# A fused attention and two-expert layer on eight cores: first keys loaded in parts, paced weight casts, shared PSUM banks, and twelve output rows computed inside the last head pair

## The chip, the cores and the metric

The kernel runs as one launch on the eight cores of one Trainium2 chip. Core c works on batch c//2 and takes half of its query rows. The time is the device time in microseconds (us) of the slowest core. A core has TensorE (PE, its weight loads shown apart as PEld), VectorE (DVE), ScalarE (ACT), GpSimd (POOL) and SyncE (SP), which only issues transfers here, and 16 DMA engines that the queues of SP, ACT and POOL share.

## The reference

The input is 4 batches of 4096 tokens of width 1024, normalised to `xn`. A core computes 2048 output rows, in 16 blocks ("rows" below) of 128: every second block of its batch.

```python
xn = layernorm(x)
q, k = rope(rmsnorm(split(xn @ Wq.T + bq))), rope(rmsnorm(split(xn @ Wk.T + bk)))   # 16 heads of 64
v = split(xn @ Wv.T + bv)
pattern = square(einsum('bqhd,bkhd->bhqk', q, k) / 64) * causal
s = xn + einsum('bhqk,bkhd->bqhd', pattern, v).reshape(B, S, D) @ Wo.T
logits = xn @ gate_w.T + gate_b              # 8 experts, the best two kept
gate = softmax(where(in_top2, logits, -inf))
moe = sum over e of gate_e * (xn @ expert_w[e] + expert_b[e])
out = x + s * silu(moe)
```

## The kernel before

**Projections.** Eight groups g of 512 tokens pass through PE: four K tiles, four Q tiles (the first four groups only, which are the core's own rows) and four V tiles each. K, Q and V go to DRAM as `ksp`, `qsp` and `vsp`. The router picks two experts per token; 39 tiles of 128 slots, sorted by expert, hold the tokens.

**Attention.** The work is cut into 320 groups b, each of two steps (128 keys against 512 queries for a pair of heads). There are eight head pairs w and four query groups qg, which need 8, 16, 24 and 32 steps, so a head pair takes 40 groups. In a group PE computes two steps of scores (`pe_scores`, L760, 4 matmuls), ACT squares each (L997), or DVE copies and squares it (L1336, L1338), and three groups later PE multiplies them with the values (`pe_av`, L777, 4 matmuls). After the last step of a unit (w, qg), `z` is copied out of PSUM (ACT L1016 or a line of DVE) and stored to `zsp`, since its place in SBUF is used again. Keys and values of head pair w come by `load_kv` (1 MB each) into one of two places.

**Experts.** `plan()` walks over the groups with a few costs per engine, decides who squares each step, and lays the "chunks" between the groups from `CH_FROM` = 92 to `CH_TO` = 278: a T chunk turns the gathered rows of a tile (L791), two H chunks multiply them by half an expert's columns (L805, 8 matmuls). The result is scaled by the gate (ACT L1010, DVE L1354) and added into `ysum` in DRAM by a scatter that accumulates (`add_rows`, POOL L1460). Three PSUM pairs serve the scores and one bank all chunks. The expert weights lie in SBUF as sixteen blocks `we`, which POOL loads and casts from float32 (`cast_block`, L1443): two during the projections, fourteen one behind the other when the projections have ended. The first H chunk waits for all sixteen. The registers that say which expert a tile has are read by `load_places` (L856), 19 tiles and then 20 at once.

**End.** After the last attention step the 16 output rows follow one another: the experts' bias (L896), `z @ Wo` (L909, 16 matmuls), three additions on DVE (L1433, L1362, L1367), the normalised row (ACT L1088), silu (L1092), the product (POOL L1574) and a last addition on POOL (L1578) or DVE; SP stores the row (L610).

Each engine runs its list in order. The lists wait for each other by semaphores, and an engine stands still while its next instruction waits. POOL and SP start their transfers within such lists too. At the end of the projections SP does this:

```python
            wait_projections(E)
            load_q(E, 0)
            load_kv(E, 0)
            for n in range(1, 4):
                load_q(E, n)
            load_kv(E, 1)
```

## Time and profile before

| | us |
|---|---|
| time, median of three runs | 1166.97 (1159.04 to 1224.8) |
| the profiled execution: its time | 1161.38 |
| its span on the slowest core (core 4) | 1159.7 |
| spans of the eight cores | 1151.7 to 1159.7 |

The mean granted clock of TensorE was 0.935 to 0.940 on all cores. The projections fill the span from 0 to 410.6 us, the first scores begin at 449.1, expert chunks lie between 607.3 and 1015.0, the last head pair begins behind them, and the output rows take the last 83.9 us. Views that cut the span into these stretches tell more than the shares of the whole.

### The profile page before, as it was taken

The numbers are of one execution on the slowest core, as the hardware profiler recorded it, in microseconds if no ns is written. First come the engines' busy times: TensorE is split into PE (matmuls) and PEld (weight loads), VectorE is DVE, ScalarE is ACT, GpSimd is POOL, SyncE is SP. The second block draws the span as 40 slices with busy tenths as digits, with TensorE's granted clock in tenths as the row PEclk, the third lists the DMA queues.
The fourth block names the chain that finished last, engine by engine and source line by source line (L and its number), as shares of the span: only waits on it lengthen the run. The fifth ranks groups of instructions, "written<-read, shape, count | busy, mean of one in ns | idle before, by whom it ended". The sixth has DMA issues, their size and how long they took to land.

```text
span 1159.7 us, 20457 instructions; the slowest of 8 cores (1151.7 to 1159.7 us)
## 1 busy us (share of the span) xinstructions
PE 922.6 (80%) x5784; PEld 359.6 (31%) x5784; DVE 725.3 (63%) x1090; ACT 643.3 (55%) x788; POOL 467.9 (40%) x366
## 2 busy tenths in 40 slices
PE   0829998999988913747789989987989989987896
PEld 0414444444433401212222323322233233222332
DVE  2548898898863503738776646554565656577486
ACT  2334646545524202757876667654766755788453
POOL 2225655555488940000004444342343434210398
PEclk9959999999998965979989999998999999999898
DMA  9982968727744379994035475573575575489575
GB/s 186 219 211 92 288 187 273 194 80 171 202 83 92 81 150 195 211 170 122 10 110 89 79 171 87 79 173 59 78 167 93 81 166 93 60 167 304 176 243 208
DMA packets 95703, 171.09 MB, mean 148 GB/s; under 512 B 15256, under 2 KB 51736, under 8 KB 91248
## 3 DMA queue, kind: packets, MB, share of 16 engines
q0 software_dynamic: 22256, 55.91, 30.8%
q1 hardware_dynamic: 68752, 104.71, 30.4%
q10 hardware_dynamic: 4592, 9.18, 2.6%
q8 instruction: 55, 0.90, 0.3%
q14 instruction: 48, 0.39, 0.1%
HBM read 128.09 MB, written 66.92 MB: 168 GB/s over the span
## 4 chain that ended last, share of the span: by engine, by line
PE 50%; DMA 11%; DVE 9%; SPq 9%; issue 8%; ACT 8%; POOL 4%; POOLq 0%; DVEq 0%; ACTq 0%
PE pbt L805 12%; PE p L644 9%; PE p L690 8%; PE p L760 8%; PE p L777 7%; ACT s_sb L997 5%; DMA zsp<-s_sb 4%; DMA s_sb<-qsp 3%; SPq L481 3%; PE p L909 2%; DVE s_we L1135 2%; DVE s_sb L1336 1%; POOL s_we L1574 1%; DMA s_we<-zsp 1%; SPq L526 1%
## 5 line engine op out<-in xcount | busy, mean ns | idle before, releaser
L997 ACT ACTIVATE s_sb<-p 128x1024 bf16<-128x1024 f32 (+3 forms) x420 | 370.4, 932 | 179.9 <-PE p L760 176.2
L760 PE MATMUL p<-s_sb 64*128 64x512 bf16 (+3 forms) x1280 | 204.0, 360 | 95.7 <-DMA s_sb<-vsp 39.9
L777 PE MATMUL p<-s_sb 128*64 128x512 bf16 (+3 forms) x1280 | 183.1, 367 | 16.8 <-ACT s_sb L1016 15.0
L644 PE MATMUL p<-s_we 128*128 128x512 bf16 x768 | 178.5, 388 | 7.7 <-DVE s_sb L1181 6.4
L805 PE MATMUL pbt<-s_we,s_sb 128*128 x624 | 162.5, 383 | 20.1 <-DVE s_sb L1349 10.7
L1336 DVE CAST s_sb<-p 128x1024 bf16<-128x1024 f32 x92 | 112.6, 1224 | 99.5 <-PE p L760 93.7
L1460 POOL DMA_INDIRECT ysum<-s_sb,s_sidx x52 | 82.1, 1579 | 163.9 <-ACT s_sb L1010 71.8
L1338 DVE TENSOR_TENSOR s_sb<-s_sb 128x1024 bf16<-128x1024 bf16 (+3 forms) x220 | 126.8, 576 | 23.3 <-DVE s_sb L1333 0.5
L760 PEld LDWEIGHTS p<-s_sb 64*128 64x128 bf16 x1280 | 58.2, 94 | 246.2 <-issue 240.7
L690 PE MATMUL p<-s_we 128*128 128x512 bf16 x512 | 124.7, 401 | 8.0 <-DVE s_we L1135 8.0
L1448 POOL DMA_INDIRECT s_sb<-xnrows,s_sidx x39 | 39.6, 1016 | 200.5 <-PE pbt L791 188.7
L1521 POOL TENSOR_TENSOR s_sb<-s_we 128x512 bf16<-128x512 f32 x64 | 80.4, 1277 | 79.2 <-DVE s_we L1135 78.5
L1328 DVE TENSOR_TENSOR s_sb<-p,s_masks 128x256 bf16<-128x256 f32 x128 | 53.9, 421 | 91.5 <-PE p L760 87.9
L1135 DVE SCALAR_TENSOR_TENSOR s_we<-p,s_bkT,s_we 128x512 f32<-128x512 f32 x128 | 87.4, 744 | 36.9 <-ACT s_sb L967 26.9
L644 PEld LDWEIGHTS p<-s_we 128*128 128x128 bf16 x768 | 74.2, 99 | 97.4 <-issue 17.6
L777 PEld LDWEIGHTS p<-s_sb 128*64 128x64 bf16 x1280 | 49.3, 109 | 114.8 <-issue 108.6
L805 PEld LDWEIGHTS pbt<-s_we,s_sb 128*128 128x128 bf16 x624 | 49.1, 97 | 110.7 <-issue 73.2
L1500 POOL TENSOR_TENSOR s_sb<-s_sb,s_rk 128x512 bf16<-128x512 f32 x64 | 67.4, 1071 | 38.5 <-DVE s_sb L1181 34.6
L967 ACT ACTIVATE s_sb<-p,s_bkT 128x512 bf16<-128x512 f32 x64 | 43.2, 685 | 53.3 <-PE p L644 48.7
L690 PEld LDWEIGHTS p<-s_we 128*128 128x128 bf16 x512 | 50.5, 102 | 69.0 <-issue 20.9
L1460 POOL DMA_INDIRECT ysum<-s_yst,s_sidx x26 | 41.2, 1585 | 72.2 <-ACT s_yst L1010 31.4
L947 ACT COPY s_we<-pbt 128x1024 bf16<-128x1024 bf16 x32 | 32.2, 1007 | 67.5 <-PE pbt L622 67.5
(117 smaller groups left out, 972.2 us busy)
## 6 DMA issues: line engine op xcount, KB each, us to landing
s_we<-x SPq DMA_DIRECT2D x48, 512.0 KB, 10.8
s_we<-we POOLq DMA_DIRECT2D x16, 1024.0 KB, 57.8
s_we<-rope SPq DMA_DIRECT2D x8, 1024.0 KB, 10.4
ksp<-s_sb SPq DMA_DIRECT2D x32, 256.0 KB, 8.8
vsp<-s_sb SPq DMA_DIRECT2D x16, 512.0 KB, 3.8
ysum<-s_sb ACTq DMA_DIRECT2D x4, 2048.0 KB, 23.8
s_sb<-ksp SPq DMA_DIRECT2D x8, 1024.0 KB, 8.1
s_sb<-vsp SPq DMA_DIRECT2D x8, 1024.0 KB, 11.7
```

Of the source, the lines that this page charges most:

```text
L644: mm = E.matmul(ptri[n % 3][:, eo * 512:(eo + 1) * 512], w[c // 4][:, c % 4 * D + ki * 128: c % 4 * D + ki * 128 + 128], xnT[g % 2][:, ki ...
L690: mm = E.matmul(ptri[n % 3][:, half * 512:(half + 1) * 512], xnT[g % 2][:, ki * 512 + r * 128: ki * 512 + r * 128 + 128], wv[half][:, ki * ...
L760: mm = E.matmul(ptri[k][:, u * 512 + off:(u + 1) * 512], kTw[w % 2][64 * u:64 * u + 64, kb * 128:(kb + 1) * 128], qT[n % 4][64 * u:64 * u ...
L777: mm = E.matmul(pz[64 * u:64 * u + 64, off:512], v_w[w % 2][:, kb * 128 + u * 64:kb * 128 + u * 64 + 64], pat[i % NPAT][:, u * 512 + off:( ...
L805: mm = E.matmul(pmo, xsT[k % 2][:, ki * 128:(ki + 1) * 128], we[half * KI + ki][:, bass.ds(te, 512)], start=(ki == 0), stop=(ki == KI - 1))
L997: E.activation(both_heads(pat[i % NPAT], off), both_heads(ptri[slot[i][0]][:, :], off), AF.Square).then_inc(s_act, 1)
L1135: E.scalar_tensor_tensor(tb[m % 2][:, 512 * j:512 * j + 512], ptri[n % 3][:, eo * 512:(eo + 1) * 512], b[:, 2 * q + eo:2 * q + eo + 1], ro ...
L1336: E.tensor_copy(P, S).then_inc(s_cpy, 1)
L1338: E.tensor_tensor(P, P, P, ALU.mult).then_inc(s_own, 1)
L1460: E.indirect_dma_start(out=y_d[half][:, :], out_offset=bass.IndirectOffsetOnAxis(ap=sidx[:, 2 * k:2 * k + 1], axis=0), in_=yst[(2 * k + ha ...
L1500: E.tensor_tensor(vst[j % 3].rearrange("p (w t u d) -> p w t u d", t=2, u=2, d=64) [:, 4 * half:4 * half + 4, rc % 2], vtmp[rc % 2][:, hal ...
L1521: E.tensor_tensor(to, T[eo], T[2 + eo], ALU.add).then_inc(s_add, 1)
```

## The change

- **Order in DRAM.** `wv` and the expert weights are laid out so that each run that a cast reads is 4 KB long, not 16 KB. Keys and values share one tensor `kvsp` whose parts hold what a query group adds; a later head pair comes in one transfer of 2 MB.
- **First head pair.** It is loaded in four parts (`load_first_kv`). SP issues parts 0 and 1 with the first queries in the first V tile of g = 7, part 2 in its second, and part 3 behind `wait_projections`. Query group qg of the first pair waits for part qg only.
- **Casts.** Two more blocks are cast in the late projections. The other twelve are issued one in every four groups from b = 2, each behind the scores of its group.
- **PSUM.** Seven banks serve scores and chunks alike; `plan()` picks the pair or the bank that comes free first. Six masked steps are squared by ACT and masked by POOL.
- **Chunks.** Experts lie at b = 60 to 250. Then come B chunks (the bias, 252 to 274, eight more later) and, at 289 to 319 within the last head pair, O chunks: `z @ Wo` for output rows 0 to 11 (two halves of eight matmuls).
- **Sums.** A tile's rows are stored plainly, one transfer of 512 KB per tile by SP (`store_rows`). From b = 250 on POOL issues the cast of Wo, the loads of z and x, and for each output row two gathers that add the rows of its two experts onto the bias (`gather_sum`). Zeroing `ysum` (four stores of 2 MB and two of 256 KB on ACT's queue) is gone.
- **Rows.** Twelve copies put x into `out` from b = 80 on. For rows 0 to 11 DVE evicts `z @ Wo` with the normalised row added, POOL multiplies by silu and adds the row to `out` by a transfer that accumulates (`pool_row`). Row k's eviction waits for the transfer of row k - 4. Rows 12 to 15 come after the last attention step, 12 to 14 with seven of eight head pairs computed ahead of the last z, and their last additions are shared by DVE and POOL in halves.
- **Registers.** `load_places` reads one tile's registers at a time.

POOL's list before, from the first gathers of expert rows (`xnrows`) at the end of the projections to the third:

```order
L1448 DMA s_sb<-xnrows,s_sidx 128x1024 [waits proj,rot,added,ld_slots,sums_zeroed,xn_stored0,xn_stored1,xn_stored2,xn_stored3]
L1448 DMA s_sb<-xnrows,s_sidx 128x1024
L1443 DMA s_we<-we 128x4096 x14
L1448 DMA s_sb<-xnrows,s_sidx 128x1024 [waits xs_turned]
```

Fourteen casts stand there in a row and wait for nothing. The same place after the change:

```order
L1655 DMA s_sb<-xnrows,s_sidx 128x1024
L1648 TENSOR_TENSOR s_sb<-s_sb,s_masks 128x2x128 [waits ld_masks,act_sq]
L1638 DMA s_we<-we 128x4x1024 [waits scores] x2
L1648 TENSOR_TENSOR s_sb<-s_sb,s_masks 128x2x128 [waits ld_masks,act_sq]
L1638 DMA s_we<-we 128x4x1024 [waits scores] x3
L1648 TENSOR_TENSOR s_sb<-s_sb,s_masks 128x2x128 [waits ld_masks,act_sq]
L1638 DMA s_we<-we 128x4x1024 [waits scores] x4
L1648 TENSOR_TENSOR s_sb<-s_sb,s_masks 128x2x128 [waits ld_masks,act_sq]
L1638 DMA s_we<-we 128x4x1024 [waits scores]
```

Twelve are left, each behind a step of attention, with the masks of POOL between them.

SP's list before, at the end of the projections (`scores` and `z_copied` are attention's own semaphores):

```order
L549 DMA ksp<-s_sb 256x1x512 [waits added] x4
L559 DMA vsp<-s_sb 128x8x256 [waits v_scaled] x2
L469 DMA s_sb<-qsp 128x512 [waits var,gate_T,routed,kq_stored0,xn_stored0,kq_stored1,xn_stored1,kq_stored2,xn_stored2,kq_stored3,xn_stored3,v_stored0,v_stored1,v_stored2]
L449 DMA s_sb<-ksp 128x4096
L451 DMA s_sb<-vsp 128x4096
L469 DMA s_sb<-qsp 128x512 x3
```

The first load stands behind the last store. After the change:

```order
L700 DMA kvsp<-s_sb 256x1x512 [waits added] x4
L579 DMA s_sb<-qsp 128x512 [waits transposed,kq_stored0,kq_stored1,kq_stored2,kq_stored3,v_stored0,v_stored1,v_stored2]
L544 DMA s_sb<-kvsp 128x2048
L579 DMA s_sb<-qsp 128x512
L544 DMA s_sb<-kvsp 128x2048
L709 DMA kvsp<-s_sb 128x8x256 [waits v_scaled]
L579 DMA s_sb<-qsp 128x512 [waits var]
L544 DMA s_sb<-kvsp 128x2048
L579 DMA s_sb<-qsp 128x512
L709 DMA kvsp<-s_sb 128x8x256 [waits v_scaled]
```

Two parts are issued ahead of the last two stores of values and a third between them. PE's list at the end of attention before, from the last scores on:

```order
L760 MATMUL p<-s_sb 128x128 x4
L777 MATMUL p<-s_sb 64x512 x4
L777 MATMUL p<-s_sb 64x384 x4
L777 MATMUL p<-s_sb 64x256 x4
L777 MATMUL p<-s_sb 64x128 x4
L896 MATMUL p<-s_eb_sb,s_gt_sb 128x512 x2
L909 MATMUL p<-s_sb,s_we 128x512 x16
```

The last two rows come sixteen times. After the change (L921 scores, L940 values, L956 `z @ Wo`):

```order
L956 MATMUL ps<-s_we 128x512 x6
L940 MATMUL ps<-s_sb 64x512 x4
L956 MATMUL ps<-s_we 128x512 x2
L921 MATMUL ps<-s_sb 128x128 x4
L940 MATMUL ps<-s_sb 64x512 x4
L940 MATMUL ps<-s_sb 64x384 x4
L940 MATMUL ps<-s_sb 64x256 x4
L940 MATMUL ps<-s_sb 64x128 x4
L956 MATMUL ps<-s_we 128x512 x64
```

The output matmuls of rows 0 to 11 now stand between scores and values, and 64 remain at the end.

```diff
-CH_FROM, CH_TO = 92, 278
+CH_FROM, CH_TO = 60, 250
+B_FROM, B_TO = 252, 274
+O_FROM, O_TO = 289, 319
+ROWS_IN = 12
...
-    wv_d = dt("wv", [2, 128, KI * 512], F32, kind="ExternalInput")
+    wv_d = dt("wv", [2, 4, 128, KI * 128], F32, kind="ExternalInput")
...
-    we_d = dt("we", [2 * KI, 128, NE * 512], F32, kind="ExternalInput")
+    we_d = dt("we", [2 * KI, 4, 128, NE * 128], F32, kind="ExternalInput")
...
-    ksp_d = dt("ksp", [C2, 128, S], BF16)
-    vsp_d = dt("vsp", [C2, 128, S], BF16)
+    kv_d = dt("kvsp", [NQG, C2, 128, 4, 512], BF16)
...
-    y_d = [dt(f"ysum{i}", [SO + 128, 512], F32) for i in range(2)]
+    y_d = dt("yslots", [NTILE * 128, D], F32)
...
+    chunks += [("B", rc, half) for rc in range(ROWS_IN) for half in range(2)]
+    NBIAS = len(chunks)
+    for rc in range(ROWS_IN):
+        chunks += [("O", rc, 0), ("O", rc, 1)]
+        if 1 <= rc <= RCO - ROWS_IN:
+            chunks += [("B", rc + ROWS_IN - 1, half) for half in range(2)]
...
+        def one_bank(now):
+            soon = min(max(free_at(j), now) for j in range(7)) + 0.1
+            return min((j for j in range(7) if max(free_at(j), now) <= soon),
+                       key=lambda j: (sum(pairs_left((j,), now)[:3]),
+                                      max(free_at(j), now)))
...
+        def load_first_kv(E, j):
+            E.dma_start(out=sb2[:, 2048 * j:2048 * j + 2048],
+                        in_=kv_d[j, 0].rearrange("p c r -> p (c r)")
+                        ).then_inc(s_kv0[j], 16)
...
+            E.dma_start(
+                out=kv[:, kv_base[w]:kv_base[w] + 8192]
+                .rearrange("p (g c) -> p g c", g=NQG),
+                in_=kv_d[:, w].rearrange("g p c r -> p g (c r)")
+            ).then_inc(s_kv[w % 2], 16)
...
+                wait_chunk(E, chunk_no["H", k, half])
+            E.dma_start(out=y_d[k * 128:(k + 1) * 128, :], in_=yst[k % 2]
+                        ).then_inc(s_yo[k % 2], 16)
...
+                        wait_first_stores(E)
+                        load_q(E, 0)
+                        load_first_kv(E, 0)
+                        load_q(E, 1)
+                        load_first_kv(E, 1)
+                    if g == NG - 1 and q == 1:
+                        E.wait_ge(s_var, NKQ)
+                        load_q(E, 2)
+                        load_first_kv(E, 2)
+                        load_q(E, 3)
                     if g + 1 < NGO:
...
+            copy_at = {80 + 8 * rc: rc for rc in range(ROWS_IN)}
...
+                if b in copy_at:
+                    rc = copy_at[b]
+                    E.dma_start(out=out_d[rc * 128:(rc + 1) * 128, :],
+                                in_=x_d[rc * 128:(rc + 1) * 128, :]
+                                ).then_inc(s_pre, 16)
...
+                if w == 0:
+                    E.wait_ge(s_kv0[qg], 16)
+                elif qg == 0:
+                    E.wait_ge(s_kv[w % 2], 16 * ((w + 1) // 2))
+            wait_bank(E, slot[i][1])
+            if slot[i][2] != slot[i][1]:
+                wait_bank(E, slot[i][2])
...
+                    E.wait_ge(s_zr, 16 * ((NZ + NQG - 1) // NQG))
+            if lo == 0 and half == 0 and rc % 4 == 0:
+                E.wait_ge(s_zc, NQ - NQG + rc // 4 + 1)
...
+                        load_places([k])
...
-            E.wait_ge(s_act, int(n_act[-1]))
-            E.wait_ge(s_cpy, int(n_cpy[-1]))
-            for rc in range(RCO):
...
+            E.wait_ge(s_zc, NQ - 1)
+            for i in range(3):
                 for half in range(2):
...
+                    wait_bank(E, last_held[tail_bank(i, half)])
+                    for hp in range(C2 - 1):
+                        o_matmul(E, bank(tail_bank(i, half)),
+                                 ROWS_IN + i, half, hp)
+            E.wait_ge(s_zc, NQ)
+            for i in range(3):
                 for half in range(2):
...
+                    o_matmul(E, bank(tail_bank(i, half)),
+                             ROWS_IN + i, half, C2 - 1).then_inc(s_o, 1)
+            for half in range(2):
+                E.wait_ge(s_te, half + 1)
+                for hp in range(C2):
+                    mm = o_matmul(E, bank(tail_bank(0, half)),
+                                  RCO - 1, half, hp)
                 mm.then_inc(s_o, 1)
...
+            E.wait_ge(s_g2[rc % 12], 16 * (rc // 12 + 1))
+            E.activation(y1[rc], y1[rc], AF.Silu).then_inc(s_sil, 1)
...
+                for rc in silu_at.get(b, []):
+                    if rc < ROWS_IN:
+                        act_xn_row(E, rc)
+                    act_silu(E, rc)
...
         def cast_block(E, j):
-            E.dma_start(out=we[j][:, :], in_=we_d[j]).then_inc(s_we, 16)
+            E.dma_start(out=we[j][:, :].rearrange("p (s c) -> p s c", s=4),
+                        in_=we_d[j].rearrange("s p c -> p s c")
+                        ).then_inc(s_we, 16)
...
+            if second:
+                E.wait_ge(s_g1[rc % 12], 16 * (rc // 12 + 1))
+            else:
+                for half in range(2):
+                    wait_chunk(E, chunk_no["B", rc, half])
...
+                out=y1[rc], out_offset=None, in_=y_d[:, :],
+                in_offset=bass.IndirectOffsetOnAxis(
+                    ap=idx[:, i:i + 1], axis=0),
+                compute_op=ALU.add).then_inc(s[rc % 12], 16)
...
+            wait_chunk(E, chunk_no["O", rc, 1])
+            E.wait_ge(s_sil, rc + 1)
+            E.tensor_tensor(yo[rc % 4], yo[rc % 4], y1[rc], ALU.mult
+                            ).then_inc(s_pr, 1)
+            E.wait_ge(s_pr, rc + 1)
+            if rc == 0:
+                E.wait_ge(s_pre, 16 * ROWS_IN)
+            E.dma_start(out=out_d[rc * 128:(rc + 1) * 128, :],
+                        in_=yo[rc % 4], accum_op=ALU.add
+                        ).then_inc(s_out[rc % 4], 16)
...
+                if tiles[n] in ((NG - 2, "K", 3), (NG - 1, "K", 0)):
+                    E.wait_ge(s_xn, RC)
+                    cast_block(E, 8 if g == NG - 2 else 9)
...
-            cast_at = {4 + 5 * i: j
-                       for i, j in enumerate((0, 1, 2, 3, *range(6, 16)))}
+            cast_at = {2 + 4 * i: j for i, j in enumerate(
+                (10, 11, 6, 12, 13, 14, 15, 0, 1, 2, 3, 7))}
...
                 if b in cast_at:
+                    E.wait_ge(s_sc, 2 * b)
                     cast_block(E, cast_at[b])
...
+                if b == first_y:
+                    E.wait_ge(s_mh, 2 * NTILE)
+                    for i in range(2):
...
+                    for w in range((NZ + NQG - 1) // NQG):
+                        load_z(E, w)
+                    for i in range(2):
+                        E.wait_ge(s_yo[i], 16 * ((NTILE + 1 - i) // 2))
+                    for rc in range(4):
+                        load_xc(E, rc)
+                    for rc in range(ROWS_IN + 6):
+                        if rc < ROWS_IN:
+                            gather_sum(E, rc, False)
+                        if rc >= 6:
+                            gather_sum(E, rc - 6, True)
+            for rc in range(ROWS_IN):
+                pool_row(E, rc)
+                if 4 <= rc < 8:
+                    gather_sum(E, rc + 8, False)
+                if 6 <= rc < 10:
+                    gather_sum(E, rc + 6, True)
```

## Rows read from the trace of the kernel before

**Rows 1.** The page: busy us of the span, share, instructions of each engine

```profile
PE 922.6 (80%) x5784; PEld 359.6 (31%) x5784; DVE 725.3 (63%) x1090; ACT 643.3 (55%) x788; POOL 467.9 (40%) x366
```

**Rows 2.** Stretches: from:to, length, busy us (instructions) by engine, clock, DMA share, GB/s

```profile
0.00:80.00 80.00, 28.45 (x163) 13.91 (x164) 28.00 (x55) 26.02 (x33) 20.28 (x26) 0.88 1.00 220
80.00:410.60 330.60, 301.56 (x1839) 145.17 (x1837) 258.82 (x402) 155.34 (x211) 213.43 (x185) 0.96 0.58 155
410.60:449.10 38.50, 0.02 (x2) 0.05 (x4) 0.00 (x0) 0.00 (x0) 10.02 (x17) 0.53 0.95 187
449.10:525.30 76.20, 48.02 (x308) 14.47 (x308) 42.76 (x66) 47.20 (x55) 0.00 (x0) 0.81 1.01 185
525.30:594.50 69.20, 54.83 (x386) 18.22 (x384) 52.80 (x86) 55.87 (x68) 0.00 (x0) 0.95 0.22 74
607.30:1015.00 407.70, 362.04 (x2376) 121.28 (x2376) 232.46 (x354) 262.66 (x318) 157.96 (x113) 0.99 0.57 105
1017.30:1075.80 58.50, 46.61 (x335) 15.79 (x334) 44.17 (x70) 47.45 (x57) 1.88 (x2) 0.97 0.96 250
1075.80:1159.70 83.90, 67.95 (x288) 25.98 (x288) 55.30 (x40) 37.34 (x34) 62.16 (x24) 0.92 0.60 204
```

**Rows 3.** PE's wait in 40 to 82 us; a piece of the chain there

```profile
PE p L678 <- DVE s_vk L1145: 22.4, 1, 22.4
...
62.12 10.78 DMA xnrows<-s_sb
```

**Rows 4.** PE's waits in 410 to 530 us (total, times, longest); a chain piece

```profile
PE p L760 <- DMA s_sb<-vsp: 39.9, 1, 39.9
PE p L777 <- ACT s_sb L1016: 14.3, 1, 14.3
...
462.65 41.82 DMA zsp<-s_sb
```

**Rows 5.** PE's lines in 607.3 to 1015: busy, mean ns, idle before and its releasers

```profile
L805 PE MATMUL pbt<-s_we,s_sb 128*128 x616 | 160.4, 383 | 19.9 <-DVE s_sb L1349 10.7 <-ACT s_sb L1005 5.2 <-issue 2.0
L760 PE MATMUL p<-s_sb 64*128 64x512 bf16 x520 | 85.3, 382 | 12.6 <-ACT s_sb L997 10.8 <-DVE s_sb L1336 1.1 <-DVE s_sb L1328 0.2
...
L791 PE MATMUL pbt<-s_ident,s_sb 128*128 128x128 bf16 x304 | 23.8, 222 | 9.3 <-issue 7.6 <-DVE s_yst L1354 0.7 <-ACT s_yst L1010 0.4
```

**Rows 6.** Line L1443, the weight casts: ns min/median/max, first and last start

```profile
L1443 POOL DMA_DIRECT2D s_we<-we x16: 558/647/716, 277.1 to 420.4; - x16
...
DMA to landing us min/median/max: 14.0/57.8/108.1
```

**Rows 7.** Three more stretches, columns as in rows 2

```profile
413.60:528.50 114.90, 50.30 (x326) 15.34 (x326) 45.75 (x73) 49.06 (x57) 7.53 (x14) 0.72 0.98 183
638.00:667.00 29.00, 26.58 (x182) 8.91 (x178) 17.61 (x29) 19.02 (x24) 12.03 (x9) 1.00 0.49 78
1044.00:1073.00 29.00, 22.42 (x158) 7.05 (x158) 21.24 (x31) 24.76 (x29) 0.00 (x0) 1.00 1.02 305
```

**Rows 8.** POOL's scatters in 638 to 667 us, columns as in rows 5

```profile
L1460 POOL DMA_INDIRECT ysum<-s_sb,s_sidx x4 | 6.3, 1573 | 12.1 <-ACT s_sb L1010 12.1
L1460 POOL DMA_INDIRECT ysum<-s_yst,s_sidx x2 | 3.1, 1570 | 5.9 <-ACT s_yst L1010 5.9
```

**Rows 9.** Line L856, the register loads: ns min/median/max, first and last start

```profile
L856 PEldq TENSOR_LOAD <-s_tex x39: 295/302/938, 410.6 to 801.5; - x39
```

**Rows 10.** Timeline in the output rows: start, us, what [idle before <- releaser]

```profile
1128.15 3.61 PE L909 MATMUL p<-s_sb,s_we 128*128 128x512 bf16 x16
1128.21 2.37 POOL L1574 TENSOR_TENSOR s_we<-s_we 128x1024 f32<-128x1024 f32 x1 [0.24 <-ACT s_we L1092]
...
1130.68 1.23 DVE L1367 TENSOR_TENSOR s_we<-s_we 128x1024 f32<-128x1024 f32 x1
...
1139.36 3.28 DVE L1367 TENSOR_TENSOR s_we<-s_we 128x1024 f32<-128x1024 f32 x1 [0.50 <-POOL s_we L1574]
```

**Rows 11.** The page's transfer issues: out<-in, queue, count, KB each, median us to landing

```profile
out<-s_we SPq DMA_DIRECT2D x16, 512.0 KB, 3.8
```

More of the change, by code:

```diff
@@ L100, in build_program @@
             for n in range(NT) if tiles[n][1] != "V"]
+    n_first_kq = int(max(n_kq[n] for n in range(NT)
+                         if tiles[n][0] == NGO + 2))
+    n_first_v = 2 * NGO + 6
     last_q = max(n for n in range(NT) if tiles[n][1] == "Q")
@@ L149, in plan, with free_at, pairs_left @@
     def plan():
-        pe = act = dve = 0.0
+        pe = act = dve = pool = 0.0
         ready, freed, av_end, z_end = {}, {}, {}, {}
         who, z_who, chunk_who = [], {}, {}
-        slot, held = [], [None] * 3
-        at = [([], []) for _ in range(NB + LAG // 2)]
-        done, chunk_end, credit = 0, 0.0, 0.0
-        left = 2 * (CH_TO - CH_FROM)
+        slot, held, ch_bank, xsT_at = [], [None] * 7, {}, {}
+        def free_at(j):
+            return freed.get(held[j], 0.0)
+        def pairs_left(taken, now):
+            return sorted(max(free_at(j), free_at(j + 1), now)
+                          for j in range(6)
+                          if j not in taken and j + 1 not in taken)
@@ L161, in fill @@
+        at = [([], []) for _ in range(NB + LAG // 2)]
+        done = 0
+        credit, left, todo = [0.0] * 3, [], []
+        for s, (lo, hi) in enumerate(windows):
+            left.append(2 * (hi - lo))
+            todo.append(sum(t == s for t in stage))
         def fill(b, half, until):
-            nonlocal pe, act, dve, done, chunk_end, credit, left
-            if b < CH_FROM or done == NP:
+            nonlocal pe, act, dve, done
+            if done == NP or b < windows[stage[done]][0]:
@@ L164, in fill @@
                 return
-            credit += (NP - done) / max(left, 1)
-            left -= 1
-            while done < NP and (credit >= 1 or (pe + 0.1 < until and
-                                                 credit > -2)):
-                c, lo, hi = pieces[done]
-                if lo == 0 and chunk_end > pe and credit < 2:
-                    break
-                pe = max(pe, chunk_end if lo == 0 else 0.0)
-                turn = chunks[c][0] == "T"
-                pe += T_COST if turn else MM_COST * (hi - lo)
+            s = stage[done]
@@ new lines, in fill @@
+            credit[s] += todo[s] / max(left[s], 1)
+            left[s] -= 1
+            while done < NP and stage[done] == s and (
+                    credit[s] >= 1 or (pe + 0.1 < until and credit[s] > -2)):
+                c, lo, hi, ends = pieces[done]
+                kind, k, part = chunks[c]
+                if kind == "O" and b < z_at[NQ - NQG + k // 4] + 2:
+                    break
+                if lo == 0:
+                    j = one_bank(pe)
+                    go = free_at(j)
+                    if kind == "H":
+                        go = max(go, xsT_at[k])
+                    if go > pe and credit[s] < 2:
+                        break
+                    pe = max(pe, go)
+                    ch_bank[c] = (j, held[j])
+                    held[j] = ("C", c)
+                    freed["C", c] = 1e9
+                pe += T_COST if kind == "T" else MM_COST * (hi - lo)
@@ L395, in build_program @@
         s_kv = [sem(f"ld_kv{i}") for i in range(2)]
+        s_kv0 = [sem(f"ld_first_kv{i}") for i in range(NQG)]
         s_qT = [sem(f"ld_q{i}") for i in range(4)]
@@ new lines, in sync_program @@
+                for c in sum(chunk_at[b - 1], []) if b >= 1 else []:
+                    if chunks[c][0] == "H" and chunks[c][2] == 1:
+                        store_rows(E, chunks[c][1])
+                for rc in freed_at.get(b, []):
+                    load_xc(E, rc + 4)
+                if b in copy_at:
[3 more added lines that the diff above has]
+                                ).then_inc(s_pre, 16)
```

659 lines of the change are left out of this document (373 added, 286 removed).

## The prediction

> **What bounds the kernel now.** I read the busy shares first: PE is busy 80% of the span and nothing else reaches 63% [rows 1], so PE sets the pace on the whole, and idle PE is what can be won. The stretches [rows 2] say where it is idle: 52 us in the first 80, 38.5 between projections and attention, where PE does nothing, 28 in 449.1 to 525.3, 46 in the stretch with the experts, 12 in the last head pair, 16 among the output rows. In the last 83.9 us nothing of attention is left, while in the last head pair PE is busy 46.6 of 58.5.
>
> Then I asked what ends each wait. Early on, one wait of 22.4 us goes back to SP's small transfers, in a stretch whose DMA engines are all taken [rows 2, 3]. At the start of attention PE waits 39.9 us for the first keys and values; right after, a copy of z waits 41.8 us for the store of an earlier z, and PE 14.3 us for that [rows 4]. All of it lies in 413.6 to 528.5, from the first of the fourteen casts to the landing of the last (420.4 + 108.1), with the DMA engines at 0.98 [rows 6, 7]. With the experts PE waits 19.9 us ahead of H chunks, mostly for the one chunk bank's eviction, 12.6 for score pairs, and 7.6 at T chunks with nothing else to show [rows 5], which is where the registers are read.
>
> **The change part by part.** I count against the profiled execution: 1159.7 of span and 1.7 around it; its 1161.4 is 5.6 below the median of 1167.0.
>
> *Early stage.* Shorter runs let SP's transfers in between the casts' pieces. The wait of 22.4 us [rows 3] holds one such store of 10.8. I take half of that, 6 us, off (bounds 0 and 12, half of the wait), because the engines stay full and the bytes the same. Two more casts on POOL late in the projections cost two issues of 0.65 us [rows 6]: 1.3 if nothing hides them. 410.6 becomes 406.
>
> *First keys early.* Parts 0 to 2 are issued two V tiles ahead, parts 0 and 1 wait only for stores of groups g up to 6, and the burst of casts is no longer in front. The 38.5 us [rows 2] go to 0.5: attention starts at 406.
>
> *Groups 0 to 62.* From 525.3 to 594.5, without casts or chunks, 386 matmuls (8 a group) make 48.25 groups in 69.2 us, 1.434 a group [rows 2]. The groups before took 76.2 us for 38.5 with 28 of idle. Paced casts and the later z stores share the queues fairly enough that I take the undisturbed pace (bound above: the old 76 - 55 = 21 more, of which the cast gate behind it hides 8): 62 x 1.434 + 2.6 for filling the pipeline = 91.5, to 497.6.
>
> *Cast gate.* The first H chunk stands at b = 62 and waits for sixteen blocks. In 114.9 x 0.98 = 112.6 us of all engines 21.0 MB went by (183 GB/s), 14.7 of them casts; the other 6.3 MB at 305 GB/s (the plain stretch of rows 7) are 20.7, so a cast costs (112.6 - 20.7) / 14 = 6.5 us of all sixteen engines; 8.0 if the casts caused it all; 3.4 if the 1.05 MB went like plain bytes [rows 7]. Twelve at 6.5 = 78, two head pairs' keys and values 14, queries, z and gathers 7: 99 from 406 is 505, against PE there at 497.6. Stall 8 (bounds 0 and 26, from 3.4 and 8.0): 505.6. I take 6.5 as only it counts the other bytes.
>
> *Groups 62 to 250 with 39 tiles.* Before, 407.7 us held 2376 matmuls: 616 + 304 of experts leave 1456, 182 groups with 38.5 tiles, PE busy 362 [rows 2, 5]. Now 188 groups and 39 tiles: busy 371. Of the idle 45.7, the 7.6 at register loads turn into 39 single loads (0.30 us each [rows 9]; half hidden, 6), and the waits for the chunk bank (10.7 + 5.2 [rows 5]) mostly go with seven banks, 14 off. The wait for score pairs stays. Idle 30 (bounds 14, if half of the rest goes too, and 45, if nothing goes), so 401 (385 to 416): 906.6.
>
> *Groups 250 to 280* are the pure pace, 43, and 24 B chunks of one matmul and one eviction, half a 1.23 [rows 10] each, 15 us on ACT and DVE, which set that pace together; half of it shows, 8: 957.6.
>
> *Gathers.* Behind group 250 POOL issues in order: Wo (two casts, 13 us), z and x (5.8 MB at 305 GB/s, 19), some 33 us; then 24 gathers of 512 KB that add; then row 0. An accumulating transfer is bounded by plain bytes, 0.52 MB / 305 GB/s = 1.72 us, and by the scatters: 0.49 x 29 = 14.2 us, less 0.7 MB of plain bytes (2.3), for six scatters of 256 KB [rows 7, 8], 1.98 each or 3.96 for 512 KB. Neither is nearer (these read at random but write SBUF, not DRAM), so I take the middle, 2.85. Row 0's output then lands 33 + 24 x 2.85 + 9 = 110 us after group 250. Row 4's eviction waits for it, and at the new pace PE comes there about 99 after group 250. Stall 12 (bounds 0 at 1.72, where it arrives at 83, and 38 at 3.96): 969.6.
>
> *Last head pair.* Forty groups, busy 46.6 [rows 2], and twelve rows of 16 matmuls at 3.6 [rows 10], 43, and 2.4 of B chunks: 92, all PE's. I take 95, since output matmuls fill the gaps that 46.6 of 58.5 leave. 1064.6. DVE has there 44 of attention and 24 evictions of half a 1.23 = 15; ACT 47 and two passes per row, which at DVE's 1.23 are 30; POOL 12 products of 2.4 [rows 10] and some 20 issues of 1.6 [rows 8], 61: each below 95.
>
> *End.* Of 83.9 us there remain 42 + 6 + 16 matmuls at 0.2225, 14.2, then two operations of 1.23 on the last row [rows 10], the store 3.8 [rows 11]: 21 with what is left of the way from the last z. End of span 1085.6.
>
> Zeroing left out, plain stores for scatters and the copies of x cost DMA time that is free in 500 to 950 (share 0.57 [rows 2]): nothing; if that cover went, 39 stores of 1.75 and 12 copies of 3.5 are 110 us of engines against 175 free.
>
> Sum: 1085.6 + 1.7 = 1087, which I round to **1085**, since the terms are known to 5 us.
>
> A row against the change: an addition on DVE took 1.23 us alone and 3.28 beside a product on POOL [rows 10]. The page "SBUF — State Buffer" of the Trainium skill, section "Who interferes with whom", says that a DVE instruction with two SBUF inputs and a GpSimd instruction that reads SBUF lock each other out; the trace agrees. What it would make here is rival D.
>
> **The rivals.**
>
> A, *no stalls at the joins*: casts at 3.4 to 5 and gathers near 1.72 take off 8 + 12, and the shared banks leave 12 us of idle with the experts instead of 30: 1085 - 38 = 1047. For it: runs are shorter, banks are seven. Against it: score waits of 12.6 [rows 5] are ACT's pace.
>
> B, *DMA sets the joins*: casts at 8.0 (+18), gathers at 3.96 (+26): 1105 with one, 1130 with both. For it speaks that both stretches were full before: 0.98 and 0.96 [rows 2, 7].
>
> C, *the first keys aren't early*: SP stands behind the stores of g = 6 and the change doesn't do what it says. Attention then still starts 36 us late, 1085 + 36 = 1121. Against it: DMA is at 0.58 in the projections [rows 2].
>
> D, *DVE becomes the last pair's bound*: if each of its some 26 squares there waits for a whole product or issue of POOL (3.28 - 1.23 = 2.05), DVE has 59 + 53 = 112 for 95: 1102.
>
> E, *slower*: rows in order behind the gathers. Each further us per gather shifts row 0's landing, and so PE, by 24 us. At p = 6.0 us the gain is gone, 1085 + 24 x 3.15 = 1161, and from p = 7.0 (24 x 4.15 = 100) the kernel is 2% slower. What speaks against it is the scatter's 3.96 as the dearest row, which also reads back from DRAM.
>
> **How the numbers follow.** Forecast (1055 to 1105) 0.55; A 0.16; B 0.15; C 0.05; D 0.05; E 0.04. The time of the likeliest is 1085. The range 1042 to 1130 takes in A, B, C and D and leaves out E and the outermost of A and B. A measurement of this kernel can tell some 2% from no change: 1144 to 1190. Faster by more: 0.92, all but E and a sum of B and C (0.04); within: 0.05; slower: 0.03.
>
> **What would show it.** PE's first scores near 406 with no wait over 2 us on keys; the first H chunk's wait on the casts under 26 us; PE's idle between b = 62 and 250 at 25 to 35 us; gathers landing 1.7 to 4 us apart; a wait of PE on an O bank of 0 to 38 us, at rows 4 to 6; 20 to 25 us from the last scores' values to the end. I would be wrong if POOL's gathers pile up beyond 4 us each, if late stores hold SP ahead of the first parts, or if the chosen banks make scores wait for chunks.

## The result, and the profile after

The changed kernel is slower: 1201.13 us as the median of four runs (1200.21 to 1207.26) against 1162.31 as the median of three runs before (1159.04 to 1166.97), a ratio of 1.034 (1.028 to 1.040, 95% interval). A fourth run before, of 1224.8, fell in a slower state of the chip and is left out, as such runs are in every table below. The forecast was 1085, the range 1042 to 1130. The profiled execution took 1201.7 us, its slowest core (now core 7) 1200.2.

The page gives PE the same share as before, of a longer span [rows 1]:

```profile
PE 964.0 (80%) x5784; PEld 351.3 (29%) x5784; DVE 687.8 (57%) x1069; ACT 661.8 (55%) x814; POOL 410.1 (34%) x350
```

The stretches answer to [rows 2]: start and end, length, busy us (instructions) of PE, PEld, DVE, ACT and POOL, granted clock, DMA share, GB/s.

```profile
0.00:80.00 80.00, 28.43 (x160) 13.86 (x160) 25.09 (x50) 25.35 (x33) 19.05 (x24) 0.89 1.01 218
...
416.70:532.00 115.30, 75.19 (x505) 23.86 (x502) 60.60 (x93) 78.58 (x94) 14.42 (x19) 0.84 0.98 188
532.00:918.00 386.00, 367.33 (x2420) 117.11 (x2420) 226.52 (x357) 268.91 (x323) 35.99 (x36) 1.00 0.41 134
918.00:976.40 58.40, 55.94 (x240) 11.68 (x240) 37.12 (x53) 40.38 (x51) 33.99 (x30) 0.59 1.00 223
...
988.80:1161.00 172.20, 103.29 (x454) 27.28 (x450) 48.62 (x71) 78.24 (x86) 53.58 (x34) 0.74 0.58 115
1161.00:1200.20 39.20, 23.06 (x104) 8.87 (x102) 17.81 (x19) 5.92 (x7) 27.70 (x15) 0.76 0.43 116
```

Up to 988.8 the kernel is ahead of the old one. The experts end at 918, not 1015. Then 32 groups of attention with the twelve output rows take 172 us, in which PE, ACT, DVE and the DMA engines are all partly idle. When no engine and no queue is full, engines must be waiting for each other; so the waits of each engine come next, here of ACT (engine, line, what it waited for: us, times, longest) from 980 on:

```profile
ACT s_we L1214 <- DMA s_we<-x: 68.3, 8, 10.3
ACT s_sb L1180 <- PE ps L921: 24.8, 17, 3.6
```

and of PE in the same stretch:

```profile
PE ps L921 <- ACT s_sb L1180: 62.6, 15, 9.9
```

L1214 normalises a row of x. Eight times, for rows 4 to 11, it waits for a load of x, some 8.5 us each; PE waits nearly as much for squares of ACT (L1180), which stand behind L1214 in ACT's list. The other cores show the same eight waits, 66 to 74 us in sum. One period on the timeline (start, us, engine, line, what):

```profile
1058.46 0.60 PE L921 MATMUL ps<-s_sb 64*128 64x512 bf16 x4
...
1061.19 0.68 DVE L1549 TENSOR_TENSOR s_we<-ps,s_we 128x512 f32<-128x512 f32 x1
1061.94 16.94 SPq L656 DMA_DIRECT2D s_we<-x  x2
...
1065.56 1.24 ACT L1214 ACTIVATE s_we<-s_we,s_st_nb,s_st_rs 128x1024 f32<-128x1024 f32 x1 [7.08 <-DMA s_we<-x]
1066.71 1.04 ACT L1220 ACTIVATE s_we<-s_we 128x1024 f32<-128x1024 f32 x1
1067.66 1.00 ACT L1180 ACTIVATE s_sb<-ps 128x1024 bf16<-128x1024 f32 x1
...
1068.80 1.04 PE L921 MATMUL ps<-s_sb 64*128 64x512 bf16 x4 [7.68 <-ACT s_sb L1180]
...
1071.30 2.53 PE L956 MATMUL ps<-s_we 128*128 128x512 bf16 x6
...
1077.80 0.69 DVE L1549 TENSOR_TENSOR s_we<-ps,s_we 128x512 f32<-128x512 f32 x1
...
1082.31 1.24 ACT L1214 ACTIVATE s_we<-s_we,s_st_nb,s_st_rs 128x1024 f32<-128x1024 f32 x1 [7.07 <-DMA s_we<-x]
```

The circle is closed: DVE evicts row k's second half (1061.19), which frees its x buffer; SP loads x for row k+4 into it (1061.94); ACT, which has stood at that row's normalisation, goes on (1065.56), does silu and then a square (1067.66); only now PE gets on with scores and values for two more groups and with them the output matmuls of the next row (1071.30), whose eviction (1077.80) frees the next buffer. From one normalisation to the next it is 16.75 us. The long SP entry is two loads shown as one. PE, paused in every turn, does many matmuls at the lower of its two clock levels, 1.2 GHz: the four matmuls of scores at 1068.80 take 1.04 us (granted clock 0.50 from 1068.7 to 1073), those at 1058.46 took 0.60 (1.00 from 1057 to 1061).

### The profile page after: what moved, and what is told of

It is laid out like the page before. It is cut to its first block, busy times and chain, and to the rows that moved or that the text cites. A ratio compares the mean times of both kernels' runs of the same rounds, so it can differ in the third digit from the quotient of the medians.

```text
span 1200.2 us, 20738 instructions; the slowest of 8 cores (1187.4 to 1200.2 us)
## 1 busy us (share of the span) xinstructions
PE 964.0 (80%) x5784; PEld 351.3 (29%) x5784; DVE 687.8 (57%) x1069; ACT 661.8 (55%) x814; POOL 410.1 (34%) x350
## 4 chain that ended last, share of the span: by engine, by line
PE 57%; DMA 13%; issue 8%; SPq 6%; ACT 6%; DVE 6%; POOL 3%; DVEq 0%; ACTq 0%; POOLq 0%
PE ps L995 12%; PE ps L921 11%; PE ps L940 10%; PE ps L805 9%; PE ps L851 6%; PE ps L956 4%; ACT s_sb L1180 4%; DMA s_we<-x 3%; DMA s_we<-we 3%; DMA kvsp<-s_sb 2%; DMA zsp<-s_sb 2%; PE ps L980 2%; DMA xnrows<-s_sb 2%; DVE s_we L1326 1%; SPq L675 1%
## 5 line engine op out<-in xcount | busy, mean ns | idle before, releaser
L1180 ACT ACTIVATE s_sb<-ps 128x1024 bf16<-128x1024 f32 (+3 forms) x437 | 386.4, 932 | 157.6 <-PE ps L921 154.8
L921 PE MATMUL ps<-s_sb 64*128 64x512 bf16 (+3 forms) x1280 | 207.2, 378 | 98.7 <-ACT s_sb L1180 78.1
L940 PE MATMUL ps<-s_sb 128*64 128x512 bf16 (+3 forms) x1280 | 194.7, 387 | 17.7 <-ACT s_sb L1202 13.6
L805 PE MATMUL ps<-s_we 128*128 128x512 bf16 x768 | 177.2, 386 | 8.7 <-DVE s_sb L1372 6.9
L995 PE MATMUL ps<-s_we,s_sb 128*128 x624 | 172.1, 384 | 15.0 <-DMA s_we<-we 9.8
L1526 DVE CAST s_sb<-ps 128x1024 bf16<-128x1024 f32 x81 | 99.1, 1224 | 111.0 <-PE ps L921 105.4
L851 PE MATMUL ps<-s_we 128*128 128x512 bf16 x512 | 124.3, 400 | 6.5 <-DVE s_we L1326 6.5
L921 PEld LDWEIGHTS ps<-s_sb 64*128 64x128 bf16 x1280 | 54.4, 95 | 252.3 <-issue 247.9
L1326 DVE SCALAR_TENSOR_TENSOR s_we<-ps,s_bkT,s_we 128x512 f32<-128x512 f32 x128 | 87.9, 744 | 35.7 <-ACT s_sb L1151 25.8
L805 PEld LDWEIGHTS ps<-s_we 128*128 128x128 bf16 x768 | 73.9, 99 | 97.5 <-issue 16.7
L940 PEld LDWEIGHTS ps<-s_sb 128*64 128x64 bf16 x1280 | 49.4, 112 | 137.6 <-issue 134.5
L1729 POOL TENSOR_TENSOR s_sb<-s_sb,s_early 128x512 bf16<-128x512 f32 x64 | 67.4, 1072 | 35.8 <-DVE s_sb L1372 31.7
L956 PE MATMUL ps<-s_we 128*128 128x512 bf16 x256 | 79.4, 448 | 0.2 <-ACT s_sb L1180 0.2
L851 PEld LDWEIGHTS ps<-s_we 128*128 128x128 bf16 x512 | 50.5, 102 | 67.1 <-issue 18.6
```

What stands on the lines that cost most here:

```text
L805: mm = E.matmul(ptri[n % 3][:, eo * 512:(eo + 1) * 512], w[c // 4][:, c % 4 * D + ki * 128: c % 4 * D + ki * 128 + 128], xnT[g % 2][:, ki ...
L851: mm = E.matmul(ptri[n % 3][:, half * 512:(half + 1) * 512], xnT[g % 2][:, ki * 512 + r * 128: ki * 512 + r * 128 + 128], wv[half][:, ki * ...
L921: mm = E.matmul(bank(slot[i][0] + u)[:, off:512], kv[64 * u:64 * u + 64, at:at + 128], qT[n % 4][64 * u:64 * u + 64, off:512], start=True, ...
L940: mm = E.matmul(pz[64 * u:64 * u + 64, off:512], kv[:, at + u * 64:at + u * 64 + 64], pat[i % NPAT][:, u * 512 + off:(u + 1) * 512], start ...
L956: return E.matmul(to, zall[hp][:, rc * 128:(rc + 1) * 128], woT[hp][:, half * 512:half * 512 + 512], start=(hp == 0), stop=(hp == C2 - 1))
L995: mm = E.matmul(bank(ch_bank[c][0]), xsT[k % 2][:, ki * 128:(ki + 1) * 128], we[half * KI + ki][:, bass.ds(te, 512)], start=(ki == 0), sto ...
```

## The experiments

Each ratio is to runs of the kernel before on the same chip; where a kernel had fewer than three runs to compare, no ratio is given. "Both" is the late normalisation with six x buffers. Stretches in this table are medians over the eight cores of each profiled execution, from the starts of score groups: to group 64, 64 to 248 (experts), 248 to 288, 288 to 319 (output rows), and from there to the end.

| kernel | us | ratio to before (95%) | first scores | to 64 | 64-248 | 248-288 | 288-319 | rest |
|---|---|---|---|---|---|---|---|---|
| before | 1159.0 to 1167.0 | | 448.2 | 107.8 | 388.8 | 80.0 | 44.6 | 86.4 |
| changed | 1200.2 to 1207.3 | 1.034 (1.028 to 1.040) | 415.6 | 118.6 | 379.3 | 75.8 | 172.9 | 34.5 |
| late norm | 1123.7 | | 415.9 | 117.5 | 379.3 | 73.6 | 90.6 | 40.0 |
| six x buffers | 1130.9 to 1135.8 | 0.974 (0.972 to 0.976) | 415.8 | 117.4 | 379.2 | 75.6 | 101.2 | 35.8 |
| both | 1125.7, 1129.2 | | 415.4 | 116.7 | 379.2 | 74.2 | 89.4 | 39.3 |
| rows after | 1167.8 to 1174.5 | 1.006 (1.000 to 1.012) | 416.8 | 117.3 | 379.0 | 74.8 | 47.8 | 126.2 |
| both, bias three times | 1136.8 to 1143.0 | 0.984 (0.980 to 0.988) | 413.4 | 117.2 | 379.2 | 97.4 | 89.4 | 39.0 |
| both, casts at once | 1125.5 to 1132.6 | 0.975 (0.971 to 0.979) | 414.9 | 118.2 | 379.1 | 75.8 | 89.2 | 39.3 |
| both, keys late | 1118.9 to 1130.0 | 0.973 (0.969 to 0.977) | 420.1 | 111.2 | 379.0 | 72.2 | 89.6 | 39.2 |
| both, 16 KB runs | 1120.9 to 1124.1 | 0.969 (0.967 to 0.972) | 411.8 | 118.6 | 378.9 | 75.4 | 89.5 | 39.2 |
| both, full-row bias | 1117.4 to 1128.4 | 0.966 (0.964 to 0.968) | 414.0 | 116.4 | 379.2 | 64.1 | 95.3 | 39.4 |
| both, gate at 74 | 1100.7 to 1110.1 | 0.955 (0.950 to 0.959) | 415.2 | 106.6 | 376.8 | 73.4 | 89.8 | 39.4 |
| both, four z places | 1116.0 to 1120.0 | 0.964 (0.962 to 0.966) | 413.8 | 117.4 | 379.8 | 73.5 | 89.4 | 39.4 |
| the last three, both | 1093.5 to 1098.1 | 0.946 (0.943 to 0.950) | 413.7 | 88.6 | 385.2 | 64.0 | 96.8 | 39.6 |

**The circle, opened at either end.** In the first kernel ACT's work on row k+4 stands two rows later:

```diff
-    for rc in range(ROWS_IN):
-        silu_at.setdefault(group_of[chunk_no[("O", rc, 0)]], []).append(rc + 4)
+    for rc in range(4, RCO):
+        silu_at.setdefault(
+            group_of[chunk_no["O", min(rc - 2, ROWS_IN - 1), 0]],
+            []).append(rc)
```

> ACT's normalisation and silu of row k+4 stand two rows later in ACT's list (at the first half of row k+2 instead of row k); everything else as in the changed kernel. Theory 1 (ACT's list: the normalisation of row k+4 waits for a load of x that starts only when row k is evicted, and the squares behind it starve PE): the 68 us of ACT's waits for x nearly vanish, the stretch from the first O chunk to the last attention step falls from 172 us to 100 to 115, time 1125 to 1145. Theory 2 (the rows are held by POOL's gathers and accumulating stores, row k's eviction behind the transfer of row k-4): no change, 1190 to 1203. Theory 3 (the low granted clock, 0.74 in that stretch, makes PE the bound by itself): the clock stays under 0.8 and the time above 1160.

In the second ACT's list is as it was, and the load has room two rows earlier (the two extra buffers are the idle `yst`; the other lines with `xc` follow suit):

```diff
...
-            if rc >= 4:
-                wait_chunk(E, chunk_no["O", rc - 4, 1])
-            E.dma_start(out=xc[rc % 4], in_=x_d[rc * 128:(rc + 1) * 128, :]
+            if rc >= 6:
+                wait_chunk(E, chunk_no["O", rc - 6, 1])
+            E.dma_start(out=xc[rc % 6], in_=x_d[rc * 128:(rc + 1) * 128, :]
...
```

> ACT's list is left as it is; x has six buffers instead of four, so the load of row k+4 starts when row k-2 has been evicted. Theory 1: ACT finds x there, its wait goes, 1125 to 1145, as when the normalisation is moved; if only the place in the list mattered and not the load, nothing would change. Theory 2: no change, 1190 to 1203. Theory 3: above 1160.

The third has both edits.

> The later normalisation and six buffers for x together. Theory 1: nothing is left to win over either alone, 1120 to 1140. Were there two separate causes in it, it would lie over 10 us below the better of the two. Theory 2: 1190 to 1203.

Moving ACT's instruction alone gave 1123.7 (one run), buffers alone 1131 to 1136, both together 1126 and 1129. ACT's wait for x with the late normalisation, from 980 to the end:

```profile
ACT s_we L1216 <- DMA s_we<-x: 2.4, 1, 2.4
```

68.3 us in eight waits became 2.4 in one. With six buffers no wait of ACT for x is left, but its silu, still early in the list, waits 17.2 us for gathered sums, and the stretch takes 101.2. The stretch of the output rows with late normalisation, on the slowest core:

```profile
991.30:1084.00 92.70, 85.78 (x450) 24.91 (x448) 50.47 (x70) 73.48 (x82) 54.23 (x34) 0.94 1.01 216
```

PE is busy 85.8 of 92.7 at a clock of 0.94; over the cores the stretch falls from 172.9 to 90.6. Theories 2 and 3 expected no change and a clock under 0.8: both fall, and the low clock went with the wait. The rest of the table's row is as in the changed kernel but for the end, 5 us longer. So the wait is worth 82 us in its stretch and 77 of the 116 us between forecast and time, and the second edit adds nothing to the first that these few runs show.

**The rows behind attention.** Here the O window is moved from groups 289 to 319 to the three groups in which only values are left (and the two rows of `last_xn_at` that then fall into one group are both kept).

```diff
-O_FROM, O_TO = 289, 319
+O_FROM, O_TO = 320, 323
```

> The twelve output rows are laid behind the last attention groups instead of within the last head pair; the rest as in the changed kernel. Theory 1: the last pair takes about 50 us as in the kernel before, the twelve rows 4 to 6 us each, the end some 30 to 40: 1110 to 1130, so undoing this one part alone makes the kernel faster than before. Theory 2: the rows still go at the pace of POOL's stores, 8 to 14 us each: 1160 to 1230. Theory 3: the clock rises with sixteen matmuls in a row, 1110 to 1130.

The time misses theory 1, on which I had built, by some 40 to 60 us, and lies in the range of theory 2. The last pair does take 48, but the rest 126. On the slowest core the evictions of the twelve rows run from 1050.9 to 1118.7, some 6 us a row: that is theory 1's pace, not the 8 to 14 of theory 2, though DVE does wait 13.2 us for row stores at the last two. Another 53 us follow, where I had 30 to 40. From 1040 on ACT waits there:

```profile
ACT s_we L1217 <- DMA s_we<-x: 25.1, 5, 8.5
ACT s_sb L1223 <- DMA s_sb<-yslots,s_idx: 24.1, 4, 7.8
ACT s_sb L1217 <- POOL s_we L1684: 11.4, 2, 7.4
```

The first is the wait of the circle again, since this kernel loads x four rows ahead at most; the second comes of the last rows' gathers, which POOL issues between its products. With the rows in the pair and ACT not caught the time is some 45 us lower (1123.7), but that compares two edits at once: a kernel with the rows behind attention and the later normalisation wasn't run, so what the place of the rows alone is worth isn't shown.

**The clock between experts and last pair.** With PE busy 55.9 of 58.4 us its clock was 0.59 there in the changed kernel. There PE computes, between scores and values, the bias of the B chunks, matmuls that contract only 8 rows (`NE`, one for each expert) of the 128 that PE's array has. Two edits of them, on the base of both fixes. Three matmuls in place of one:

```diff
-            E.matmul(bank(ch_bank[c][0]), gt_sb[0:NE, rc * 128:(rc + 1) * 128],
-                     eb_sb[0:NE, half * 512:(half + 1) * 512],
-                     start=True, stop=True).then_inc(s_mb, 1)
+            for again in range(3 if rc < ROWS_IN else 1):
+                mm = E.matmul(bank(ch_bank[c][0]),
+                              gt_sb[0:NE, rc * 128:(rc + 1) * 128],
+                              eb_sb[0:NE, half * 512:(half + 1) * 512],
+                              start=True, stop=True)
+            mm.then_inc(s_mb, 1)
```

> On top of the later normalisation and six x buffers, each of the 24 bias matmuls between the experts and the last head pair is done three times over the same bank, so that TensorE has more to do where its granted clock fell to 0.59 to 0.76 in the changed kernel; the result is the same. Theory 1 (the clock falls there because PE, without expert chunks, pauses more often): the clock in that stretch stays over 0.9 and the stretch gets 5 to 12 us shorter in spite of 48 more matmuls, 1113 to 1124. Theory 2 (the clock falls for another reason, the full DMA engines or the work before it): the clock stays, the 48 matmuls cost 0.4 us each, 1140 to 1148.

All 128 rows in place of the first 8 (`NE`):

```diff
-            E.matmul(bank(ch_bank[c][0]), gt_sb[0:NE, rc * 128:(rc + 1) * 128],
-                     eb_sb[0:NE, half * 512:(half + 1) * 512],
+            E.matmul(bank(ch_bank[c][0]), gt_sb[:, rc * 128:(rc + 1) * 128],
+                     eb_sb[:, half * 512:(half + 1) * 512],
...
```

> Base as in the last four. The bias matmuls work on all 128 rows of the array instead of 8 (the other 120 rows of both operands are zeros, cleared at the start), the count and the result stay. Theory 1 (the granted clock falls between the experts and the last head pair because of the 8-row matmuls): the clock there rises from 0.64 to over 0.85 and the stretch from 71 to 58 to 64 us, 1112 to 1121. Theory 2 (it falls for another reason): clock 0.6 to 0.76 and 1124 to 1130 as in the base.

From 925 to 970 on core 1, first with the bias as it was, then three times, then with full rows:

```profile
925.00:970.00 45.00, 43.76 (x179) 8.63 (x177) 27.17 (x39) 30.94 (x39) 19.93 (x23) 0.54 1.01 238
```

```profile
925.00:970.00 45.00, 44.91 (x157) 9.10 (x157) 19.18 (x28) 22.10 (x28) 17.15 (x12) 0.50 1.04 248
```

```profile
925.00:970.00 45.00, 37.91 (x249) 12.26 (x248) 38.64 (x61) 37.35 (x49) 19.86 (x13) 1.00 1.03 252
```

21, 45 and 21 of the matmuls in these rows are bias. Over the cores the clock there is 0.50 to 0.88, then 0.50 or 0.51 on seven of eight, then 0.86 to 1.00. More 8-row matmuls leave PE no pause and the lower level all the time, and make the stretch 23 us longer; as many as at first, on full rows, take 10 us off it. My theory of pauses falls, and so do the full DMA engines (1.01 to 1.04 in all three rows); on this evidence the 8-row matmuls are what PE did when its clock fell. They aren't all of it: with about as many of them (23 and 19), cores 0 and 6 of the base kept 0.85 and 0.88, and what differs there I didn't find. The other 120 rows were zeros, so this doesn't tell whether data in them matter. Of the 10 us the output rows give back 6: PE comes to them earlier, and ACT's silu now waits for gathered sums, on core 1 with full rows from 975 to 1090,

```profile
ACT s_sb L1223 <- DMA s_sb<-yslots,s_idx: 8.3, 3, 4.2
ACT s_we L1223 <- DMA s_we<-yslots,s_idx: 4.0, 2, 2.1
```

where with 8 rows no such wait on that core reached 2 us in sum. On core 7 of the kernel with full rows ACT stands 26 us in two squares in this stretch, and PE behind it, while POOL goes on; the trace puts it down to another core or an unknown queue. That execution is the one of 1128.4, the others took 1117.4 to 1119.2; I left it open.

**What the early parts are worth.** Each is undone on the base of both fixes: all casts at once, without their wait; the first keys and queries behind `wait_projections`; 16 KB runs in `wv` and `we`. Each cut shows the main lines of its edit.

```diff
-            cast_at = {2 + 4 * i: j for i, j in enumerate(
-                (10, 11, 6, 12, 13, 14, 15, 0, 1, 2, 3, 7))}
+            for j in (10, 11, 6, 12, 13, 14, 15, 0, 1, 2, 3, 7):
+                cast_block(E, j)
...
```

> The same base; the twelve casts are issued at once when the projections have ended, as in the kernel before, not one in every four groups. Theory 1 (pacing lets keys, queries and z through): the early groups lose 15 to 25 us, as the stretch before had 28 of idle, 1140 to 1155. Theory 2 (the bytes are the same, and the first H chunk waits for the last cast either way): the stall moves from the cast gate to the z store and the time stays, 1122 to 1132.

```diff
...
             wait_projections(E)
-            load_first_kv(E, 3)
+            for n in range(4):
+                load_q(E, n)
+                load_first_kv(E, n)
```

> The same base; the four parts of the first head pair's keys and the first queries are all loaded after the last store of the projections. Theory 1 (the early load is worth what attention starts earlier): attention starts 8 to 15 us later, 1134 to 1145. Theory 2 (the cast gate absorbs it, since the first H chunk waits for the casts anyway): 1125 to 1131.

```diff
...
-            E.dma_start(out=we[j][:, :].rearrange("p (s c) -> p s c", s=4),
-                        in_=we_d[j].rearrange("s p c -> p s c")
-                        ).then_inc(s_we, 16)
+            E.dma_start(out=we[j][:, :], in_=we_d[j]).then_inc(s_we, 16)
...
```

> The same base; the value and expert weights lie in DRAM as in the kernel before, with runs of 16 KB. Theory 1 (shorter runs let SP's small transfers through): 6 to 15 us slower, 1133 to 1143, with a longer PE wait near 60 us. Theory 2 (the wait near 60 us is set by bytes, not by run length; it was 22.4 us before and 23.5 after): no change, 1124 to 1131.

Theory 2 holds three times: none makes the kernel slower by more than some 0.7%, and the comparison can't tell less, as "both" has two runs, on another chip, and it goes by ratios (its 1125.7 and 1129.2 against some 1163 there are 0.968 and 0.971). Group 64 starts at 533, 531 and 530 us, with both fixes alone at 532. Nor does any bring back the 448 us of the kernel before: attention starts at 415 with the casts at once and at 420 with the keys late. The kernel before had both together; no run undoes both. What changes is which wait PE meets. In 400 to 545 us, keys late:

```profile
PE ps L993 <- DMA s_we<-we: 16.9, 1, 16.9
PE ps L919 <- DMA s_sb<-kvsp: 12.9, 1, 12.9
```

and with 16 KB runs:

```profile
PE ps L924 <- DMA s_sb<-kvsp: 26.1, 2, 22.1
```

**The gate.** One edit moves the first expert chunk, one gives the first four z places of their own in `early`, and the last kernel has both with the full-row bias.

```diff
-CH_FROM, CH_TO = 60, 250
+CH_FROM, CH_TO = 74, 250
```

> Base as in the last four, with the first expert chunk at group 74 instead of 60, so that PE has fourteen more groups of attention ahead of the wait for the casts; the chunks still end at 250. Theory 1 (the early stretch is set by the bytes of the casts, and only the gate makes PE feel it): the wait of 9 us at the first H chunk goes, group 64 starts 8 to 12 us earlier, 1114 to 1121. Theory 2 (waits for keys and z take up what the gate gives): 1124 to 1130.

```diff
...
+        zst += [early[:, 512 * i:512 * i + 512] for i in range(2)]
+
+        def z_buf(n):
+            return zst[n] if n < 4 else zst[n % 2]
...
```

> Base as in the last four, with four places instead of two for the first z, so that no copy of z waits for a store behind the casts. Theory 1 (the bytes set the early stretch): the z wait of 13 us goes and the wait at the cast gate grows by as much, 1123 to 1131. Theory 2 (the waits add up): 13 us less, 1112 to 1118.

> The last three together on the same base. If bytes set the early stretch and the gate alone shows them, the four places for z add to the later gate what they could not alone: 1095 to 1110 with a raised clock, 1105 to 1118 without. If each is absorbed elsewhere: 1118 to 1130.

Four z places alone leave the first 64 groups at 117.4 us, against 116.7: the wait for the z store is gone, and the wait at the gate is 21 to 25 us on the cores, where it was 5 to 19 with both fixes alone; the times, 0.964 against 0.968 and 0.971, tell no more. Core 0 with four z places, and then the slowest core of the last kernel:

```profile
PE ps L1004 <- DMA s_we<-we: 23.9, 1, 23.9
```

```profile
PE ps L1004 <- DMA s_we<-we: 7.0, 1, 7.0
```

The first H chunk starts at 525 to 530 on the cores of the changed kernel, at 521 to 528 with four z places and at 522 to 531 in the last kernel: the casts end about when they did, and what differs is what PE has done by then. The later gate alone brings 10 us in the first 64 groups and 12 up to group 248, and its times are better than either theory said. The z places, with the full-row bias of the last kernel, bring 18 more in the first 64 groups (88.6), but 8 of them come back at the gate behind, which leaves some 10: what was absorbed shows once the gate is partly out of the way. All three give 0.946 of the time before (0.943 to 0.950), the best kernel of the study.

## Why the prediction was wrong

- **The step that failed** is *Last head pair*: "ACT 47 and two passes per row, which at DVE's 1.23 are 30; ... each below 95". ACT's busy time was near that (78.2 in 988.8 to 1161). But a sum of busy times says nothing of the place of a waiting instruction. Row k+4's normalisation waits for a load that row k's eviction starts, and stands at row k's first half, ahead of squares that PE needs to reach row k's second half. Both facts stand in the changed kernel's code (`load_xc` at `freed_at`, `silu_at`); I weighed POOL's order for rival E and DVE's for D, and didn't follow ACT's list past its durations. 95 became 190 (980.7 to 1170.3 on the slowest core, from the first scores of group 280 to the end of the last values); earlier loads or late normalisation take 72 or 82 us of it away. By the same marks the sum is off by 115: 11 up to group 280, 95 in the last pair, 9 at the end.
- **Without that wait** the time is near the forecast's upper bound: 1131 to 1136 with earlier loads, 1123.7 with late normalisation, which lies in the range, 39 above 1085. The largest part of that is the last pair still, 113 (980.2 to 1093.4) for 95. PE is busy 96.4 in it, near the 92 foreseen, and so idle for 17: output matmuls didn't fill all the gaps. The longest wait is 4.5 us at the last values, for a square that stands behind a silu for which ACT waits 6.4 us, until the gathered sums of a late row have come. The rest are the mis-sized terms below.
- *Early stage*: no gain. The first stretch shows a share of 1.01 and the same PE time as before, and 16 KB runs give the same first 80 us (PE busy 28.3, its wait 22.9). The 6 us for shorter runs are shown by no run.
- *First keys early*: 415.6, not 406; PE waited 6.6 us for the parts, and the early stage's gain was missing.
- *Groups 0 to 62, cast gate*: I took the undisturbed pace and a stall of 8. PE waited 13.6 us for a z store and 9.8 at the gate:

```profile
PE ps L940 <- ACT s_sb L1202: 13.6, 2, 13.4
PE ps L995 <- DMA s_we<-we: 9.8, 1, 9.8
PE ps L921 <- DMA s_sb<-kvsp: 6.6, 1, 6.6
```

  This answers to [rows 4], where the z wait already stood. The sum of bytes said 505 for the last cast; the first H chunk started at 528.3 and group 64 came at 534: as all orders of the same transfers give 530 to 534, the price of a cast or of what goes beside it was too low. So the 33 us by which attention starts earlier bring 22 at group 64.
- *Groups 62 to 250*: 401 foreseen, 386 measured (532 to 918, by its matmuls some 185 groups for 188), with 19 us of idle for 30, between the forecast and the 12 of rival A. Waits for the chunk bank fell from 15.9 to 1.6 us, as foreseen; those at score pairs, which I had staying, from 12.6 to 7.9; what stands as `issue` at the expert chunks, where the registers are read, from 9.6 to 6.2.
- *Groups 250 to 280*: 51 for the pure pace and half the evictions, and 12 for the gathers behind them. It took 63 (917.9 to 980.7), so the sum came out, by luck: the clock of 0.59 wasn't foreseen, and no wait for the gathers came. Group 280 starts 11 behind the forecast, as group 250 did.
- *Gathers*: the first was issued at 926.4, the last at 998.95, 3.2 us apart on average where I took 2.85. No wait of PE at an O bank came of it; rival E, the slower side, named the right effect (rows in order behind an engine that stands) at the wrong engine. Accumulating stores landed in 5.7 us, median. Rival D didn't come: DVE was busy 48.6 of 172, and 50.5 of 92.7 with late normalisation.
- *End*: 21 foreseen, 28 to 30 measured over the cores, from the last values to the end of the span (the table's last column starts earlier, at group 319). On the slowest core the 64 matmuls took 16.9 for 14.2, and 13.0 follow them, where I had some 6. Two POOL passes for each of four rows fall into the end, which the sum didn't have:

```profile
L1679 POOL TENSOR_TENSOR s_sb<-s_sb 128x1024 f32<-128x1024 f32 x4 | 10.1, 2522 | 0.0
L1681 POOL TENSOR_TENSOR s_we<-s_we,s_sb 128x1024 f32<-128x1024 f32 x4 | 9.4, 2346 | 0.6
```
